# Reordering one block's projections and moving small work between engines in a macaron FFN–attention–FFN kernel

## The chip, the cores and the metric

The kernel runs on one core of a Trainium2 chip. The core has five instruction queues that run side by side: TensorE (PE: matmuls and transposes, results in PSUM), VectorE (DVE), ScalarE (ACT), GpSimd (POOL) and SyncE (SP, which issues the DMAs here). They are tied together by semaphores. The metric is the device time of one execution in microseconds (us); a kernel is run several times and the median stands for it.

## What is computed

`x` has 4 sequences of 2048 rows of 256 values, in float32. Three stages, each added to `x`:

```python
x = x + 0.5 * ffn(layernorm(x), w_up, w_down)
x = x + attn(layernorm(x), Wq, Wk, Wv, Wo)
x = x + 0.5 * ffn(layernorm(x), w_up, w_down)
```

The FFN has two linear layers (256 to 1024, exact gelu, 1024 to 256) with ternary weights: `sign(w)` where `|w| > 0.5 * mean(|w|)`, and 0 elsewhere. Ahead of each layer the row is divided by its root mean square. The sums of `|w|` over a whole matrix are the "weight sums" of the change.

The attention has 16 heads of 64. Each block of 128 queries sees the keys of its own block and of its two neighbours (within 127 positions), and 128 side keys of its sequence: side key `g` is the projection of the sum of the 16 normalised rows of group `g`. These sums over groups of 16 rows are the "side sums". The softmax has an extra logit of zero: the denominator is `sum(exp(x - m)) + exp(-m)` with `m = max(max(x), 0)`.

## The kernel before

All of `x` (8192 rows, 64 blocks of 128) stays in SBUF. `build` runs `prepare`, then `ffn_phase` (FFN a, with the weights' preparation), `attention_phase`, and `ffn_phase` again (FFN c). Products that need float32 accuracy are made from two f16 halves: a high half (the value cast to f16, by ACT) and a low half (the rest, by DVE or POOL).

**FFN a.** A tile has 512 rows, 16 tiles in all. `magnitudes` (L398) sums the absolute weights on DVE, per partition, into `absum`. On POOL `constants` ends with an all-reduce over the partitions (L266); `ternary` (L404 to L414) waits for it, makes two thresholds and then the ternary weights, and `turn_weights` (L583) transposes these on PE. The first tile's row scale comes from POOL: `rstd(0)` takes a power (L271) and two small steps (L273, L275), after the all-reduce in POOL's queue; then DVE inverts (L330), `turn(0)` transposes the rows (L525) and the up projection (L540) begins. Beside its FFN, each tile t of 512 rows gets its second layer norm two tiles later: DVE writes the normalised rows in float32 (L378, into the `scratch` buffer), and `side` (L564) multiplies them on PE by `group_one_hot`, 8 float32 matmuls per call, two calls per tile. In 8 of the tiles ACT (L650) and DVE (L454) also split the attention's weights, in 32 chunks; a "chunk tile" below is one of these.

**Attention.** One block after the other, 16 slots per block, one per head. In slot u PE scores head u+4 (4 score banks), DVE takes mask and maximum (L1315), ACT the exponential (L1247); the high half of the probabilities comes from ACT (L1263) or, for every fourth head, DVE (L1327), the low half from POOL (L985); SP transposes both by DMA (L959), and three slots later PE multiplies them by the values (L1108). Between these, each slot has one piece of a projection ("item", L1015), in an order written out by hand in `PIECES`: V1, Q0, XTR (the transpose of the block three ahead, 128 normalised rows) with Q1, K0, K1, OUTP (the output projection of the block before, four pieces: the first two need YT0, the last two YT1), V0. YT1 and YT0 transpose the halves of the attention's result. Projections of two pieces alternate between the two `item_ps` banks: PE may begin an item when the low half of the item two before has been read out. The readout of an item is a copy by ACT (`high`, L1224) and a subtraction by DVE (`low`, L1307), OUTP's an addition to `x` by DVE alone (`add_out`, L1332). Both engines take them at a fixed slot in their own order (`due`), two slots behind the item's last piece. K0 needs the transposed rows of XTR, both halves of them. The denominators (L1365) are an addition of 128x8 on DVE in slots 1 and 9, the reciprocal follows in slots 2 and 10. In the first block of a sequence SK1 and SV1 (side keys and values) are put into the order, in the last one SK0 and SV0.

The lists that the change touches:

```python
V1, Q0, XTR, Q1, K0, YT1, K1, OUTP, YT0, V0 = PLAIN = range(10)
FIRST_ORDER = [SK1, V1, Q0, XTR, Q1, SV1, K0, YT1, K1, OUTP, YT0, V0]
LAST_ORDER = [V1, Q0, XTR, Q1, K0, YT1, K1, SK0, OUTP, YT0, V0, SV0]
PIECES = [[(V1, 0)], [(V1, 1)], [(Q0, 0)], [(Q0, 1)], [(XTR, 0), (Q1, 0)], [(Q1, 1)], [(K0, 0)], [(K0, 1), (YT1, 0)],
          [(K1, 0)], [(K1, 1)], [(OUTP, 0)], [(OUTP, 1)], [(OUTP, 2)], [(OUTP, 3)],
          [(YT0, 0), (V0, 0)], [(V0, 1)]]
```

Of the kernel before, what the change touches and what calls it, by code (L numbers as in the profile page):

```python
# [14 lines left out]
RMAX = bass.bass_isa.ReduceOp.max  # L15
RADD = bass.bass_isa.ReduceOp.add
# [64 lines left out]
def ffn_phase(nc, w, x_in=None, out=None):  # L81
# [4 lines left out]
    with ExitStack() as ctx:  # L86
# [25 lines left out]
        squares = scratch[:, 0:FF]  # L112
# [9 lines left out]
        group32 = sb("group_one_hot32", [P, GPB], F32)  # L122

        if first:
# [6 lines left out]
            absum, absum_all = sb("absum", [P, 2], F32), sb("absum_all", [P, 2], F32)  # L131
# [17 lines left out]
        absum_ready, absum_everywhere = sem("absum_ready"), sem("absum_everywhere")  # L149
# [5 lines left out]
        const_ready, group_ready = sem("const_ready"), sem("group_ready")  # L155
# [82 lines left out]
        def _(pool):  # L238
# [4 lines left out]
            def constants():  # L243
# [43 lines left out]

            if first:
                constants()
            rstd(0)  # L290
            for t in range(NTILE + 1):
                if t >= 1:
                    hidden_rms(t - 1)
                if t + 1 < NTILE:
                    rstd(t + 1)
                if first and t >= 1:
                    rstd_second(t - 1)

        @block.vector
        def _(dve):  # L300
# [99 lines left out]

            def ternary():

                dve.wait_ge(absum_everywhere, 1)
                nc.vector.tensor_scalar(thr[:], absum_all[:], 1.0 / (FF * D), 0.5, ALU.mult,  # L404
                                        ALU.mult).then_inc(tern_step, 1)
                nc.vector.tensor_scalar(neg_thr[:], absum_all[:], 1.0 / (FF * D), -0.5, ALU.mult,
# [54 lines left out]
            nc.vector.tensor_copy(group32[:], w.group16[:]).then_inc(group_ready, 1)  # L461
# [55 lines left out]
        def _(pe):  # L517
# [50 lines left out]
            def turn_weights():  # L568

                pe.wait_ge(consts_ready, 2)  # L570
# [25 lines left out]
            pe.wait_ge(group_ready, 1)  # L596
# [18 lines left out]
        def _(act):  # L615
            def x_hi(p):
# [3 lines left out]
                nc.scalar.activation(xt[HI][p % 2][:], xT_ps[:], ACT.Copy).then_inc(xhi_ready, 1)  # L620

# [35 lines left out]
            for n in STEPS:  # L657
# [3 lines left out]
                if i >= 2 and t + 1 < NTILE:  # L661
                    x_hi(2 * (t + 1) + i - 2)
                if chunk_of(n):
# [3 lines left out]
def attention_phase(nc, w):  # L667
# [23 lines left out]
    V1, Q0, XTR, Q1, K0, YT1, K1, OUTP, YT0, V0 = PLAIN = range(10)  # L691
# [774 lines left out]
```

## Time and profile before

| | us |
|---|---|
| median of 3 runs | 2192.09 (2191.43 to 2194.49) |
| profiled execution | 2187.97 |
| its span in the trace | 2186.2 |
| FFN a, to the attention's first work | 0 to 311 |
| attention | 311 to 1933 |
| FFN c | 1933 to 2186 |

| engine | busy us | share of the span |
|---|---|---|
| PE (matmuls) | 2061.4 | 94% |
| ACT | 1932.2 | 88% |
| DVE | 1886.4 | 86% |
| POOL | 1322.1 | 60% |

The busy time is an average over three stages, and a busy PE is not PE at its peak, since the ends of matmuls are modelled. In a timeline row the columns are the start in us, the duration in us, the engine, the line, the operation, output<-input with its shape, and in brackets the idle time of that engine before it with what ended it. In the view by windows each engine's busy time stands with its number of instructions, then the granted TensorE clock as a share of full speed, then the DMA engines' share.

### The profile page before, as it was taken

To read this page: it belongs to the slowest core of one execution; us is meant where nothing else is said; L and a number is where in the kernel's file an instruction comes from. 1 tells how busy PE (TensorE), PEld (TensorE's weight loads), DVE (VectorE), ACT (ScalarE), POOL (GpSimd) and SP (SyncE) were. 2 spreads that over 40 slices of the span, in tenths; PEclk is the share of its full clock that TensorE was granted. 3 is DMA by queue.
4 is the path that set the end of the run, shared out by engine and by line. 5 is a ranking of instruction groups with operands and counts; after the bars stand their busy time and mean duration, and the time that the engine had idled before them with its cause. 6 is when DMAs were issued, how large, how long until landed. Compare 5 with 4: busy or idle time off the path is not lost. (4 is left out here: it accounts for less than half of the span.)

```text
span 2186.2 us, 77384 instructions
## 1 busy us (share of the span) xinstructions
PE 2061.4 (94%) x30283; PEld 1595.0 (73%) x30283; DVE 1886.4 (86%) x4775; ACT 1932.2 (88%) x4178; POOL 1322.1 (60%) x1295
## 2 busy tenths in 40 slices
PE   4999988999999999999999999999999999979999
PEld 2677767777777777777777777777777777756666
DVE  6999967999899898999888999898888999867776
ACT  4899848999999899999989999999999999969997
POOL 2223315777777677777767777776777777722221
PEclk9999989999999999999999999999999999999999
DMA  6888737999999999999999999999999999958898
GB/s 193 154 163 161 150 68 110 168 176 173 169 173 172 136 172 172 170 170 170 176 146 158 172 171 177 173 171 157 148 171 174 175 171 176 163 91 175 180 179 181
DMA packets 1341580, 355.53 MB, mean 163 GB/s; under 512 B 1321760, under 2 KB 1340192, under 8 KB 1341216
## 3 DMA queue, kind: packets, MB, share of 16 engines
q1 hardware_dynamic: 1341216, 350.59, 100.0%
q8 instruction: 239, 3.92, 0.7%
q14 instruction: 125, 1.02, 0.2%
HBM read 14.68 MB, written 8.39 MB: 11 GB/s over the span
## 5 line engine op out<-in xcount | busy, mean ns | idle before, releaser
L985 POOL TENSOR_TENSOR probs_split<-probs,probs_split 128x512 f16<-128x512 f32 (+1 forms) x1026 | 1149.0, 1133 | 421.0 <-DVE probs_split L1327 297.6
L1315 DVE CUSTOM_DVE_ANT_0 probs<-score_ps,mask,neg_qk_scale 128x512 f32<-128x512 f32 (+1 forms) x1028 | 740.9, 721 | 90.0 <-PE score_ps L1086 88.4
L1247 ACT ACTIVATE probs<-probs,minus_max 128x512 f32<-128x512 f32 (+1 forms) x1027 | 718.6, 700 | 92.6 <-DVE minus_max L1315 86.9
L1108 PEld LDWEIGHTS y_ps<-v_parts,probsT 128*128 128x128 f16 x11904 | 467.0, 98 | 74.6 <-DMA probsT<-probs_split 3.5
L1108 PE MATMUL y_ps<-v_parts,probsT 128*128 128x64 f16 x11904 | 513.7, 193 | 4.0 <-DMA probsT<-probs_split 3.9
L1263 ACT ACTIVATE probs_split<-probs 128x512 f16<-128x512 f32 (+1 forms) x770 | 471.1, 612 | 17.3 <-DMA probsT<-probs_split 3.0
L1083 PE MATMUL score_ps<-k_parts,q_parts 64*128 64x384 f16 (+3 forms) x2604 | 379.9, 286 | 20.7 <-DVE minus_max L1315 17.5
L1086 PE MATMUL score_ps<-k_parts,q_parts 64*128 64x384 f16 (+3 forms) x2604 | 379.9, 286 | 0.0
L1083 PEld LDWEIGHTS score_ps<-k_parts,q_parts 64*128 64x128 f16 x2604 | 195.6, 94 | 138.2 <-DVE minus_max L1315 45.3
L1015 PE MATMUL item_ps<-b_xT,wk_split 128*128 128x128 f16 x3168 | 220.4, 219 | 39.7 <-DVE b_xT L1307 36.1
L1015 PEld LDWEIGHTS item_ps<-b_xT,wk_split 128*128 128x128 f16 x3168 | 180.6, 98 | 62.8 <-DVE b_xT L1307 41.7
L1015 PE MATMUL item_ps<-b_xT,wq_split 128*128 128x128 f16 x3120 | 218.2, 220 | 1.2 <-DVE b_xT L1307 0.9
L1015 PE MATMUL item_ps<-wo_split,yT_parts 128*128 128x256 f16 x1560 | 213.2, 273 | 5.0 <-DVE k_parts L1307 3.5
L1015 PE MATMUL item_ps<-wv_split,b_xT 128*128 128x512 f16 x786 | 212.3, 380 | 0.0
L1086 PEld LDWEIGHTS score_ps<-k_parts,q_parts 64*128 64x128 f16 x2604 | 195.6, 94 | 0.0
L1247 ACT ACTIVATION_READ_ACCUMULATOR probs<-probs,minus_max 128x1 f32 x1027 | 193.1, 188 | 0.0
L1015 PEld LDWEIGHTS item_ps<-b_xT,wq_split 128*128 128x128 f16 x3120 | 178.5, 98 | 18.7 <-issue 14.4
L1015 PEld LDWEIGHTS item_ps<-wo_split,yT_parts 128*128 128x128 f16 x1560 | 134.1, 98 | 34.2 <-issue 14.4
L1307 DVE TENSOR_TENSOR q_parts<-item_ps,q_parts 128x512 f16<-128x512 f32 x130 | 89.9, 692 | 53.6 <-ACT q_parts L1224 53.5
L345 DVE TENSOR_TENSOR h_split_c<-h_c,h_split_c 128x1024 f16<-128x1024 f32 x64 | 78.4, 1225 | 58.2 <-ACT h_split_c L631 57.1
L280 POOL TENSOR_TENSOR h_rms_c<-mean_square_c,pow_exp_c 128x4 f32<-128x4 f32 x16 | 16.6, 1039 | 165.2 <-ACT scratch_c L635 165.2
L286 POOL TENSOR_TENSOR rstd_a<-var_eps_a,pow_exp_a 128x4 f32<-128x4 f32 x16 | 17.9, 1121 | 162.0 <-DVE var_eps_a L369 162.0
(165 smaller groups left out, 3633.1 us busy)
## 6 DMA issues: line engine op xcount, KB each, us to landing
probsT<-probs_split SPq DMA_TRANSPOSE x1025, 3.9
out_x<-x_resident SPq DMA_DIRECT2D x64, 128.0 KB, 2.0
x_resident<-in_L_attn_x SPq DMA_DIRECT2D x56, 128.0 KB, 2.7
h_a<-in_L_ffn_w_up SPq DMA_DIRECT2D x1, 1024.0 KB, 5.8
scratch_a<-in_L_ffn_w_down SPq DMA_DIRECT2D x1, 1024.0 KB, 8.1
x_resident<-in_L_attn_x SPq DMA_DIRECT2D x2, 512.0 KB, 9.4
raw_q_a<-in_L_attn_Wq SPq DMA_DIRECT2D x1, 1024.0 KB, 11.8
raw_k_a<-in_L_attn_Wk SPq DMA_DIRECT2D x1, 1024.0 KB, 11.8
```

The source lines that it names most:

```text
L280: nc.gpsimd.tensor_tensor(h_rms[:], ms[t % 2][:], pow_exp[:, 1], ALU.pow).then_inc(h_rms_step, 1)
L286: nc.gpsimd.tensor_tensor(rstd2[:], var_eps2[:], pow_exp[:, 0], ALU.pow).then_inc(rstd2_ready, 1)
L345: nc.vector.tensor_tensor(h_parts[LO][n % RING_H], h[n % 2], h_parts[HI][n % RING_H], ALU.subtract).then_inc(hlo_ready, 1)
L985: nc.gpsimd.tensor_tensor(parts_of[ring(at, v)][:, LO, low_columns(place_of(at, v))], probs[v % NBUF][:, cols], parts_of[ring(at, v)][:, H ...
L1015: last = nc.tensor.matmul(out, left(k, a), right(k, b), start=(k == 0 and m == 0), stop=(k == n - 1 and m == 2))
L1083: even = nc.tensor.matmul(score_ps[v % NBUF][:, t * P:(t + n) * P], qs[0:DH, j % 2, q_part, cols], kr[0:DH, slot:slot + n, k_part, cols], ...
L1086: odd = nc.tensor.matmul(score_ps[v % NBUF + 1][:, t * P:(t + n) * P], qs[DH:P, j % 2, q_part, cols], kr[DH:P, slot:slot + n, k_part, cols ...
L1108: last = nc.tensor.matmul(out, pt[ring(at, v)][:, low * a + t, :], vr[:, slot, b, h * DH:(h + 1) * DH], start=(n == 0), stop=(n == len(pas ...
L1247: nc.scalar.activation(probs[v % NBUF][:, cols], probs[v % NBUF][:, cols], ACT.Exp, bias=bias[:, j % 2, h:h + 1], scale=-1.0, accum_out=su ...
L1263: nc.scalar.activation(parts_of[ring(at, v)][:, HI, cols], probs[v % NBUF][:, cols], ACT.Copy).then_inc(phi_done[v % 4], 1)
L1307: nc.vector.tensor_tensor(dst, src, hi, ALU.subtract).then_inc(lo_done, 1)
L1315: nc.vector.tensor_tensor_reduce(out=probs[v % NBUF][:, cols], in0=score_ps[v % NBUF][:, cols], in1=mask_of(at, v), scale=w.neg_qk_scale[: ...
```

## The change

It does four things, in the FFN a and the attention; FFN c runs the same code without the steps marked `first`.

1. **Weight sums spread by TensorE.** POOL's all-reduce goes. PE transposes `absum` (128x2), DVE sums the two rows and puts the sums on a 2x2 diagonal, PE multiplies a matrix of ones by it, and DVE reads the thresholds out of PSUM.
2. **Side sums from f16 halves.** ACT makes a high half of the normalised rows (128x512, two per tile, `second_high`), POOL the low half (`second_low`), and `side` has 16 f16 matmuls in place of 8 float32 ones. The float32 copy of the group matrix goes; the `squares` buffer becomes bf16 to make room.
3. **Denominators on GpSimd.** The addition moves from DVE's slots 1 and 9 to POOL's slots 6 and 14; DVE's reciprocal waits for POOL instead of for its own step.
4. **Order and banks of the attention's items.** OUTP's first two pieces take slots 6 and 7, K0 slots 8 and 9, OUTP's last two slots 10 and 11, K1 slots 12 and 13. Each kind of item has one fixed bank.

```diff
-                pool.wait_ge(absum_ready, 2)
-                nc.gpsimd.partition_all_reduce(absum_all[:], absum[:], P, RADD).then_inc(absum_everywhere, 1)
...
+            def second_low(p):
+                pool.wait_ge(xn2hi_ready, p + 1)
+                nc.gpsimd.tensor_tensor(xn2_parts[LO][p % 2], xn2[p % 2], xn2_parts[HI][p % 2],
+                                        ALU.subtract).then_inc(xn2lo_ready, 1)
...
                 if t + 1 < NTILE:
                     rstd(t + 1)
-                if first and t >= 1:
+                if first and t >= 2:
+                    second_low(2 * (t - 2))
+                    second_low(2 * (t - 2) + 1)
+                if first and 1 <= t <= NTILE:
                     rstd_second(t - 1)
...
+            def sum_magnitudes():
+
+                dve.wait_ge(absum_turned, 1)
+                step_of(nc.vector.tensor_reduce(absum_all[:], g_bank[0:2, 0:P], AX_X, ALU.add))
+                nc.vector.tensor_scalar(diagonal2[:], w.ident32[0:2, 0:2], absum_all[:], None,
+                                        ALU.mult).then_inc(absum_summed, 1)
...
                 t, half = divmod(p, 2)
-                pe.wait_ge(xn2_ready, 2 * p + 2)
+                pe.wait_ge(xn2lo_ready, p + 1)
...
-                        last = nc.tensor.matmul(g_ps[:, k, c * GPB:(c + 1) * GPB], xn2[half][:, c % 2, k * P:(k + 1) * P],
-                                                group32[:], start=True, stop=True)
+                        for s in (HI, LO):
+                            last = nc.tensor.matmul(g_ps[:, k, c * GPB:(c + 1) * GPB],
+                                                    xn2_parts[s][half][:, c % 2, k * P:(k + 1) * P], w.group16[:],
+                                                    start=(s == HI), stop=(s == LO))
...
+                pe.wait_ge(absum_ready, 2)
+                nc.tensor.transpose(g_bank[0:2, 0:P], absum[:], w.ident32[:]).then_inc(absum_turned, 1)
+                pe.wait_ge(absum_summed, 1)
+                nc.tensor.matmul(g_bank[:, P:P + 2], ones4[0:2, :], diagonal2[:], start=True,
+                                 stop=True).then_inc(absum_everywhere, 1)
...
+            def second_high(p):
+                act.wait_ge(xn2_ready, 2 * p + 2)
+                if p >= 2:
+                    act.wait_ge(side_done, p - 1)
+                nc.scalar.activation(xn2_parts[HI][p % 2], xn2[p % 2], ACT.Copy).then_inc(xn2hi_ready, 1)
...
-    V1, Q0, XTR, Q1, K0, YT1, K1, OUTP, YT0, V0 = PLAIN = range(10)
+    V1, Q0, XTR, Q1, YT1, K0, OUTP, K1, YT0, V0 = PLAIN = range(10)
     SK0, SK1, SV0, SV1 = range(10, 14)
-    FIRST_ORDER = [SK1, V1, Q0, XTR, Q1, SV1, K0, YT1, K1, OUTP, YT0, V0]
-    LAST_ORDER = [V1, Q0, XTR, Q1, K0, YT1, K1, SK0, OUTP, YT0, V0, SV0]
+    FIRST_ORDER = [SK1, V1, Q0, XTR, Q1, SV1, YT1, K0, OUTP, K1, YT0, V0]
+    LAST_ORDER = [V1, Q0, XTR, Q1, YT1, K0, SK0, OUTP, K1, YT0, V0, SV0]
+    BANK_OF = {V1: 0, Q0: 1, Q1: 0, K0: 0, OUTP: 1, K1: 0, V0: 1, SK1: 1, SV1: 1, SK0: 0, SV0: 0}
...
-    PIECES = [[(V1, 0)], [(V1, 1)], [(Q0, 0)], [(Q0, 1)], [(XTR, 0), (Q1, 0)], [(Q1, 1)], [(K0, 0)], [(K0, 1), (YT1, 0)],
-              [(K1, 0)], [(K1, 1)], [(OUTP, 0)], [(OUTP, 1)], [(OUTP, 2)], [(OUTP, 3)],
+    PIECES = [[(V1, 0)], [(V1, 1)], [(Q0, 0)], [(Q0, 1)], [(XTR, 0), (Q1, 0)], [(Q1, 1)], [(OUTP, 0)], [(OUTP, 1), (YT1, 0)],
+              [(K0, 0)], [(K0, 1)], [(OUTP, 2)], [(OUTP, 3)], [(K1, 0)], [(K1, 1)],
               [(YT0, 0), (V0, 0)], [(V0, 1)]]
...
-                banked = [n for n in range(at) if order[n] not in TURNS]
-                before = sum(n >= len(prefix) for n in banked) if j >= 0 else -1
-                return bank_of_item(len([k for k in PRE_ORDER if k not in TURNS]) + before), at - banked[-2]
+                same = [n for n in range(at) if order[n] not in TURNS and BANK_OF[order[n]] == BANK_OF[kind]]
+                return item_ps[BANK_OF[kind]], at - same[-1] if same else None
...
+                    if h in (6, 14):
+                        denominators(at, u + 1)
...
-                    if h in (1, 9):
-                        denominators(at, u - 2)
                     if h in (2, 10):
-                        invert_denominators()
+                        invert_denominators(at, u - 3)
```

## Rows read from the trace of the kernel before

**Rows 1.** Busy time by windows: start:end, length, engines, clock, DMA share.

```profile
149.80:166.20 16.40, 16.40 (x123) 11.90 (x122) 16.15 (x46) 14.90 (x23) 5.28 (x7) 1.00 0.90 161
248.20:264.60 16.40, 16.40 (x122) 11.91 (x122) 14.67 (x42) 13.47 (x19) 5.13 (x7) 1.00 0.71 141
864.20:877.40 13.20, 12.54 (x258) 11.19 (x255) 11.04 (x30) 12.10 (x30) 9.26 (x9) 1.00 1.17 170
877.40:888.66 11.26, 10.98 (x149) 7.16 (x148) 11.04 (x28) 11.06 (x26) 9.37 (x10) 1.00 1.14 176
```

**Rows 2.** Waits in the attention: engine, line, releaser: us in total, times, longest.

```profile
DVE probs L1315 <- PE score_ps L1086: 88.4, 76, 2.1
ACT probs L1247 <- DVE minus_max L1315: 86.9, 199, 1.3
...
PE item_ps L1015 <- DVE b_xT L1307: 37.1, 59, 0.9
```

**Rows 3.** Timeline of the start, all engines.

```profile
15.19 0.41 POOL L266 PARTITION_ALL_REDUCE absum_all_a<-absum_a  x1 [10.49 <-issue]
15.63 0.17 DVE L404 TENSOR_SCALAR thr_a<-absum_all_a 128x2 f32<-128x2 f32 x1 [1.90 <-POOL absum_all_a L266]
...
24.73 1.07 PE L583 MATMUL y_ps_a<-ident,h_split_a 128*128 128x128 f16 x8 [0.35 <-ACT w_down_ternary_T L645]
...
26.15 1.68 POOL L271 TENSOR_TENSOR pow_out_a<-pow_in_a,pow_exp_a 128x8 f32<-128x8 f32 x1 [10.55 <-issue]
...
29.37 0.88 PE L525 MATMUL xT_ps_a<-ident,x_normed_a 128*128 128x128 f32 x3 [3.57 <-DVE x_normed_a L334]
```

**Rows 4.** Groups by form in the FFN a: line, operation, count, busy us, mean ns.

```profile
L454 DVE SCALAR_TENSOR_TENSOR wk_split<-raw_k_a,inv_a,wk_split 128x256 f16<-128x256 f32 x8 | 3.8, 477 | 0.0
...
L432 DVE TENSOR_REDUCE wmax_all_a<-g_ps_a 4x1 f32<-4x128 f32 x1 | 0.3, 272 | 0.0
```

**Rows 5.** Timeline of one call of `side` in the FFN a, PE.

```profile
161.19 0.96 PE L564 MATMUL g_ps_a<-group_one_hot_a,scratch_a 128*128 128x8 f32 x8
...
162.01 0.38 PE L540 MATMUL h_ps_a<-w_up_ternary_T,xTh_a 128*128 128x512 f16 x1
```

**Rows 6.** Groups by form in the attention, POOL and ACT.

```profile
L985 POOL TENSOR_TENSOR probs_split<-probs,probs_split 128x512 f16<-128x512 f32 x896 | 1030.9, 1164 | 328.4 <-DVE probs_split L1327 251.5 <-ACT probs_split L1263 77.0
...
L1263 ACT ACTIVATE probs_split<-probs 128x512 f16<-128x512 f32 x672 | 420.2, 625 | 14.3 <-DMA probsT<-probs_split 1.7
```

**Rows 7.** Three DVE lines: count, duration in ns min/median/max, first and last start.

```profile
L334 DVE TENSOR_SCALAR x_normed_a<-x_resident,mean_var_a,in_scale_a x64: 401/406/415, 28.8 to 274.2; 128x256 f32<-128x256 f32 x64
```

```profile
L1356 DVE TENSOR_SCALAR b_x_normed<-x_resident,b_mean_var,b_rstd x67: 411/1023/1037, 314.3 to 1922.4; 128x256 f32<-128x256 f32 x67
```

```profile
L1365 DVE TENSOR_TENSOR denominator<-prob_sums,extra_logit x129: 155/675/789, 344.3 to 1926.4; 128x8 f32<-128x8 f32 x129
```

**Rows 8.** Timeline of one block of the attention, PE, slots 5 to 7.

```profile
869.75 0.51 PE L1108 MATMUL y_ps<-v_parts,probsT 128*128 128x64 f16 x12
870.92 0.83 PE L1015 MATMUL item_ps<-b_xT,wk_split 128*128 128x128 f16 x12 [0.66 <-DVE b_xT L1307]
871.59 0.51 PE L1108 MATMUL y_ps<-v_parts,probsT 128*128 128x64 f16 x12
871.94 0.83 PE L1015 MATMUL item_ps<-b_xT,wk_split 128*128 128x128 f16 x12
```

**Rows 9.** Timeline of the same block, ACT and DVE.

```profile
874.27 0.57 ACT L1224 ACTIVATE k_parts<-item_ps 128x512 f16<-128x512 f32 x1
...
877.39 0.72 ACT L1247 ACTIVATE probs<-probs,minus_max 128x512 f32<-128x512 f32 x1 [0.69 <-DVE minus_max L1315]
...
883.68 0.48 DVE L1332 SCALAR_TENSOR_TENSOR x_resident<-item_ps,vo_scale,x_resident 128x256 f32<-128x256 f32 x1
```

**Rows 10.** Timeline in the first block of a sequence, DVE and PE.

```profile
1144.91 0.69 DVE L1307 TENSOR_TENSOR v_parts<-item_ps,v_parts 128x512 f16<-128x512 f32 x1
```

```profile
1144.89 0.84 PE L1015 MATMUL item_ps<-b_xT,wk_split 128*128 128x128 f16 x12 [0.39 <-DVE q_parts L1307]
```

More of the change, by code:

```diff
@@ L111, in ffn_phase @@
         scratch = sb("scratch", [P, 2 * FF], F32)
-        squares = scratch[:, 0:FF]
+        squares = scratch[:, 0:FF // 2].bitcast(BF16)
+        xn2_high = scratch[:, FF // 2:FF].bitcast(F16)
+        xn2_low = [sb(f"x_normed2l{b}", [P, 2 * D], F16) for b in range(2 if first else 0)]
+        xn2_parts = [[xn2_high[:, b * 2 * D:(b + 1) * 2 * D].rearrange("p (c d) -> p c d", c=2) for b in range(2)],
+                     [t[:].rearrange("p (c d) -> p c d", c=2) for t in xn2_low]]
         xn2 = [scratch[:, FF + b * 2 * D:FF + (b + 1) * 2 * D].rearrange("p (c d) -> p c d", c=2) for b in range(2)]
@@ L290, in _ @@
             rstd(0)
-            for t in range(NTILE + 1):
-                if t >= 1:
+            for t in range(NTILE + (2 if first else 1)):
+                if 1 <= t <= NTILE:
                     hidden_rms(t - 1)
@@ L662, in _ @@
                     x_hi(2 * (t + 1) + i - 2)
+                if first and i in (1, 2) and 2 <= t < NTILE + 2:
+                    second_high(2 * (t - 2) + i - 1)
                 if chunk_of(n):
@@ L703, in attention_phase @@
     FIRST_SIDE = {0: SK1, 5: SV1}
-    LAST_SIDE = {9: SK0, 15: SV0}
+    LAST_SIDE = {10: SK0, 15: SV0}
     TURNS = (XTR, YT1, YT0)
@@ L849, in __init__ @@
                 self.his = PRE_ITEMS + 4 * BATCH + (NI - 1) * NBLK
[L851 to L853 removed]
         def pre_bank(index):
             return y_ps[0] if PRE_ORDER[index] == XTR else \
[L857 removed]
+                item_ps[(sum(k not in TURNS for k in PRE_ORDER[index:]) - 1) % 2]
         def side_item(at, j, h):
@@ L986, in split_low, with denominators @@
                                         parts_of[ring(at, v)][:, HI, cols], ALU.subtract).then_inc(plo_done.sem, 1)
+            def denominators(at, v):
+                j, h = divmod(v, H)
+                eight = slice(h - 7, h + 1)
+                extra_done.wait(pool, at.halves + 2 * j + half(v))
+                nc.gpsimd.tensor_tensor(denom[:], sums[:, j % 2, eight], extra[:, j % 2, eight],
+                                        ALU.add).then_inc(denom_done.sem, 1)
             def body(at, b):
@@ L1003, in _ @@
             start = At(0, 0)
+            pool.wait_ge(cleared, CLEARED)
+            denominators(start, -1)
             for v in range(SPLIT_AHEAD):
@@ L1357, in normalise_x, with invert_denominators @@
                                         ALU.mult).then_inc(xn_done, 1)
-            def denominators(at, v):
-                j, h = divmod(v, H)
-                eight = slice(h - 7, h + 1)
-                extra_done.wait(dve, at.halves + 2 * j + half(v))
-                mark(nc.vector.tensor_tensor(denom[:], sums[:, j % 2, eight], extra[:, j % 2, eight], ALU.add))
-            def invert_denominators():
-                step_done()
+            def invert_denominators(at, v):
+                denom_done.wait(dve, at.halves + 2 * (v // H) + half(v))
                 mark(nc.vector.reciprocal(rden[:], denom[:]))
@@ L1431, in _ @@
             count["base"], count["n"] = before + PER_ROUND * BATCH * ROUNDS, 0
-            denominators(end, -1)
-            invert_denominators()
+            invert_denominators(end, -1)
             normalise_y(end, -1, end.items)
```

27 lines of the change are left out of this document (12 added, 15 removed).

## The prediction

> **What bounds the kernel now.** I read the stages apart, first by the busy time in windows, then by waits, then one block row by row. In the FFN a, PE is busy for the whole of both windows of one tile [rows 1]: that stage is PE's, and what PE is spared counts, up to the next engine. In a chunk tile that is DVE, 16.15 of 16.40 us, with ACT at 14.90; in the other tile DVE has 14.67 and ACT 13.47. FFN c holds nothing of the change but one cast that goes.
>
> In the attention no engine is full over a block. The two windows of one block show why the mean misleads: from 877.40 to 888.66 ACT is busy 11.06 and DVE 11.04 of 11.26 us, while from 864.20 to 877.40 ACT has 12.10, DVE 11.04 and PE 12.54 of 13.20 [rows 1]. The first stretch holds the wait that the change is after: PE comes to K0 and waits for the low half of XTR, 37.1 us in 59 blocks [rows 2]. In this block it is 0.66 us of idle; from start to start it is more, 869.75 to 870.92 is 1.17 us where the next pair takes 871.94 - 871.59 = 0.35, so 0.82 [rows 8]. It goes on: DVE waits for the scores behind it (88.4 us in all), ACT's exponentials for DVE's maximum (86.9) [rows 2], the largest of these in the block 0.69 us at 877.39 [rows 9].
>
> **The change part by part.**
>
> *Weight sums.* Before, DVE is idle for 1.90 us until the all-reduce has ended, and the thresholds come at 15.63 [rows 3]. So DVE had its own work done at 13.73. The new way puts two small DVE steps ahead of that work, priced by the reduction of 4x128 at 0.27 [rows 4], so 0.5, and waits for one transpose and one product, some 0.4: thresholds at about 14.6, 1.0 earlier. The ternary steps and the transposes hang on them, so the last transposes, 24.73 + 1.07 = 25.80, end at 24.8. The first tile's transposes start at 29.37, held by POOL's power, which starts at 26.15 after 10.55 us of idle that nothing else explains, behind the all-reduce, which had 10.49 [rows 3]. Without the all-reduce I take both pauses as gone. Then POOL is done long before 24.8, and the first tile follows the weights: 29.37 - 24.8 = 4.5 us gained. If a pause before the power stays, it begins when the power's input is there: 13.73 + 10.55 + 1.68 + 1.54 (from the power's end to the transposes now, 29.37 - 27.83) = 27.5, a gain of 1.9. Bounds: 1.0 (only the thresholds) to 5.3 (the steps between transposes and up projection close up as well). Taken: -4.5.
>
> *Side sums.* One call takes PE 162.01 - 161.19 = 0.82 us for 8 float32 products [rows 5]. The new call has 16 f16 products of 8 columns. The nearest row is twelve f16 products of 64 columns in 0.35 us, 29 ns each [rows 8], so 16 in 0.47, and 8 float32 ones give 0.82: a gain of 0.35, or some 0.47 should narrower ones be quicker still; bounds 0 and 0.6, and 0.37 is taken. Two calls per tile: 0.75. ACT gets two copies per tile at 0.625 [rows 6]: 14.90 + 1.25 = 16.15 in a chunk tile, 13.47 + 1.25 = 14.72 otherwise. The 32 chunks (8 of each of four weights [rows 4]) at 4 a tile make 8 chunk tiles; there DVE and ACT at 16.15 stand in PE's way, so I count nothing. Of the 16 tiles, the first two have no side sums yet (they come two tiles later) and 8 have chunks, so 6 are left: 6 x 0.75 = 4.5 gained. The last call now goes over ACT and POOL before PE, 0.62 + 1.16 [rows 6], of which shorter products give back most: +0.2. Sum -4.3.
>
> What speaks against it is POOL's part, two subtractions per tile at 1.16 us [rows 6]. A DVE operation of one form takes 406 ns in the FFN a, where POOL has little, and 1023 in the attention (least 411), where POOL subtracts; the addition of 128x8 takes 155 at its shortest and 675 mostly [rows 7]. So DVE stands while POOL subtracts, for up to 0.6 here. The Trainium skill, "SBUF — State Buffer", section "SBUF: two separate sides", has the rule: the port pair that VectorE and GpSimd share is an exclusive lock for the whole instruction, and the loser blocks fully. The pairs of durations agree. By that rule the FFN a would lose up to the whole of a subtraction in each tile; that is a rival below, priced from rows alone. If no collision takes place, the sum above holds.
>
> *Denominators.* DVE is spared twice 0.675 per block [rows 7]. POOL gets two steps of 128x8, which at DVE's 0.155 and a few tenths on POOL fit into its idle time (9.26 of 13.20 busy [rows 1]). The reciprocal comes four slots behind, so I see no new wait; who is queued behind it on DVE if POOL were late is the mask and maximum of the next head. I count nothing, because DVE's relief lies in its idle stretch; its worth is that DVE doesn't take the place of ACT below.
>
> *Order of the items.* OUTP's pieces don't need XTR, so the 0.82 in slot 6 goes, if the bank is free: Q0's low half has long been read. The first stretch shrinks by 0.82 at most (ACT keeps 12.10 - 0.57 of work there, K0's copy [rows 9] having left). K1's copy and subtraction move into the second stretch, where both engines are full: ACT 11.06 + 0.57 = 11.63, DVE 11.04 + 0.69 (a subtraction of this form [rows 10]) = 11.73 against 11.26 now. With the 0.22 of idle that DVE keeps there now the stretch takes 11.95, 0.69 longer. Net per block 0.69 - 0.82 = -0.13. Bounds: the whole 0.82 gained (ACT and DVE catch up in the first stretch, where they now have over 1 us of idle), or a loss of 0.35: OUTP's addition, 0.48 [rows 9], moves two slots forward among full engines, and the low half of K0, which the next block's scores in slot 12 read, ends later than before; 0.69 + 0.48 - 0.82. I take -0.13, nearest to the row of the full stretch: 59 x -0.13 = -7.7.
>
> *Ends of sequences.* With one bank per kind, OUTP in a first block waits for SV1's low half, 1144.91 to 1145.60, where K0 began at 1144.89 [rows 10]: +0.7. In a last block SK0 sits between K0 and the scores: +0.2, an estimate. Four sequences: +3.6.
>
> *FFN c:* one cast less, -0.1.
>
> Sum: -4.5 - 4.3 - 7.7 + 3.6 - 0.1 = -13.0. The profiled execution took 2187.97, so 2175.0; the median of the runs, 2192.09, lies 4.1 higher, so **2179.1 us**. Own range, with attention from -0.35 to +0.06 per block: 2166 to 2190.
>
> **The rivals.**
>
> *The stall is gained whole.* PE's 0.82 comes back in all 59 blocks, because ACT and DVE have slack in the first stretch, and the exponentials run three heads ahead, so that they can use it. -48.4 in place of -7.7: 2138. For it: PE has the longest busy time of the three over the block (12.54 + 10.98 against ACT's 12.10 + 11.06 [rows 1]), and DVE loses 1.35 us of work. Against it: the second stretch has no room for K1's readout, and ACT alone at 23.16 us plus a copying pause is hardly shorter than PE.
>
> *Slower: the second stretch decides.* K1's readout and OUTP's addition lengthen the chain from maximum to exponential there by 0.69 + 0.48, more than the first stretch gives back, +0.35 per block, 59 x 0.35 = +20.7 in place of -7.7: 2207.5. It decides from the point where ACT or DVE waits in slots 12 to 15 for longer than 0.82 us more than now. For it: both engines at 98% there [rows 1]; against it: DVE's denominators are gone from both sides of that stretch.
>
> *POOL holds DVE in the FFN a.* Each tile's first subtraction meets DVE's normalising steps. In 8 chunk tiles DVE's 16.15 + 1.16 = 17.31 passes PE's 16.40 [rows 1, 6]: +7.3; in the other 6 the gain falls to 0.57 each, 3.4. +3.9 in place of -4.3: 2187.3.
>
> *The change doesn't do what it says:* PE passes K0's slot and waits instead in slot 12, for K0's low half. That is the start of the slower rival, and in its mild form within the forecast's range.
>
> **How the numbers follow.** A measurement of this kernel can tell about 0.2%, 4.4 us, from no change: faster means below 2187.7, slower above 2196.5. Chances: forecast 0.52, stall gained whole or nearly (2138 to 2160) 0.20, slower rival 0.15, POOL holding DVE 0.13. Faster: 0.45 of the forecast, 0.20, and 0.05 of the last, 0.70. Same: 0.06 of the forecast, 0.06 of the last, 0.02 of the slower one, 0.14. Slower: 0.13, 0.02 and 0.01, 0.16. The range takes in the whole stall nearly to its end and most of the slower rival: 2140 to 2203.
>
> **What would show it.** Start: the power on POOL without ten microseconds of idle, the first tile's transposes near 24.8. FFN a: a call of `side` near 0.4 us, tiles without chunks near 15.5 to 15.7, chunk tiles at 16.2 to 16.4; DVE's normalising steps at 406 ns, or some near 1 us if POOL holds them. Attention: no wait of PE for `b_xT` at K0; the block 0.13 shorter by the forecast, 0.82 with the stall gained whole, 0.35 longer by the slower rival; ACT's and DVE's idle time in slots 10 to 15 tells which. I am wrong if the period moves by more than 0.3, or if the start gives less than 2.

## The result, and the profile after

The changed kernel takes 2185.17 us (median of 15 runs, 2180.03 to 2189.61), the kernel before 2190.68 in the same comparison (15 runs, 2188.41 to 2194.49). The ratio is 0.9976, 95% interval 0.9967 to 0.9984: 5.3 us faster. The direction was forecast, the size was not: the forecast was 13.0 us, 2.5 times as much.

The profiled execution of the changed kernel has a span of 2183.8 us, 2.4 less than that of before. It divides as follows. The start, in the timeline of all engines:

```profile
11.81 0.37 PE L591 MATMUL g_ps_a<-ident,absum_a 128*2 128x128 f32 x1 [11.81 <-DVE absum_a L408]
12.30 0.28 DVE L414 TENSOR_REDUCE absum_all_a<-g_ps_a 2x1 f32<-2x128 f32 x1 [0.64 <-PE g_ps_a L591]
12.61 0.22 DVE L415 TENSOR_SCALAR diagonal_a<-ident,absum_all_a 2x2 f32<-2x2 f32 x1
12.89 0.58 PE L593 MATMUL g_ps_a<-diagonal_a,ones_a 2*128 2x2 f32 x2 [0.70 <-DVE diagonal_a L415]
...
14.73 0.15 DVE L421 TENSOR_SCALAR thr_a<-g_ps_a 128x2 f32<-128x2 f32 x1
...
14.91 1.67 POOL L273 TENSOR_TENSOR pow_out_a<-pow_in_a,pow_exp_a 128x8 f32<-128x8 f32 x1 [10.49 <-DVE pow_in_a L333]
...
24.68 1.06 PE L542 MATMUL xT_ps_a<-ident,x_normed_a 128*128 128x128 f32 x4
```

The thresholds come at 14.73 (before: 15.63 [rows 3]), the power on POOL at 14.91, released by its input at that moment, and the first tile's transposes at 24.68 in place of 29.37. That is 4.69 us. The borders of the attention, PE's timeline of the kernel before and then of the changed one:

```profile
314.80 0.48 PE L1041 MATMUL y_ps<-ident,b_x_normed 128*128 128x128 f32 x1 [3.96 <-DVE b_x_normed L1356]
...
1938.78 0.45 PE L525 MATMUL xT_ps_c<-ident,x_normed_c 128*128 128x128 f32 x1 [6.24 <-DVE x_normed_c L334]
```

```profile
308.81 0.48 PE L1080 MATMUL y_ps<-ident,b_x_normed 128*128 128x128 f32 x1 [3.96 <-DVE b_x_normed L1395]
...
1936.11 0.48 PE L542 MATMUL xT_ps_c<-ident,x_normed_c 128*128 128x128 f32 x1 [6.07 <-DVE x_normed_c L344]
```

From the first transposes to the attention, FFN a takes 308.81 - 24.68 = 284.13 us, before 314.80 - 29.37 = 285.43: a gain of 1.30. The attention takes 1627.30 against 1623.98: 3.32 longer. FFN c is 0.3 longer. Sum: -4.69 - 1.30 + 3.32 + 0.3 = -2.4. Of the 3.32, 1.29 us lie in the very last output projection. Its 24 products take 2.78 us from 1929.76 in the kernel before, where the granted clock is 1.00 (2.4 GHz), and 4.07 us from 1925.97 in the changed kernel, where it is 0.67 over 1926 to 1930, part of it at the lower level of 1.2 GHz. PE had been idle for 1.50 us just ahead of them in both.

**FFN a.** Two windows of one tile each (a chunk tile and one without chunks), then POOL's and DVE's timeline in a chunk tile, then the group of one DVE line in 35 to 290 us:

```profile
142.20:159.20 17.00, 15.53 (x121) 10.55 (x120) 16.76 (x46) 15.70 (x26) 8.14 (x8) 1.00 0.80 154
242.40:257.90 15.50, 15.38 (x121) 10.56 (x120) 15.25 (x42) 14.41 (x22) 7.86 (x8) 1.00 0.92 163
```

```profile
149.76 1.67 POOL L273 TENSOR_TENSOR pow_out_a<-pow_in_a,pow_exp_a 128x8 f32<-128x8 f32 x1 [0.89 <-DVE pow_in_a L333]
...
159.85 1.16 POOL L292 TENSOR_TENSOR x_normed2l_a<-scratch_a 128x512 f16<-128x512 f32 x1 [2.63 <-ACT scratch_a L649]
166.79 1.67 POOL L273 TENSOR_TENSOR pow_out_a<-pow_in_a,pow_exp_a 128x8 f32<-128x8 f32 x1 [0.89 <-DVE pow_in_a L333]
...
172.46 1.80 POOL L292 TENSOR_TENSOR x_normed2l_a<-scratch_a 128x512 f16<-128x512 f32 x1 [2.87 <-ACT scratch_a L649]
```

```profile
172.02 1.22 DVE L355 TENSOR_TENSOR h_split_a<-h_a,h_split_a 128x1024 f16<-128x1024 f32 x1
173.16 1.57 DVE L344 TENSOR_SCALAR x_normed_a<-x_resident,mean_var_a,in_scale_a 128x256 f32<-128x256 f32 x2
174.65 0.72 DVE L388 TENSOR_SCALAR scratch_a<-x_resident,mean_var_a,rstd_a 128x256 f32<-128x256 f32 x2
```

```profile
L344 DVE TENSOR_SCALAR x_normed_a<-x_resident,mean_var_a,in_scale_a 128x256 f32<-128x256 f32 x60 | 32.0, 575 | 0.5
```

PE is no longer full in a chunk tile, DVE is: 16.76 of 17.00 us, where it had 16.15 of 16.40 [rows 1]. The power comes once per tile, so a chunk tile lasts 166.79 - 149.76 = 17.03 us, 0.63 more than the tile of [rows 1]. Seven tiles in a row last 17.02 to 17.04, where the kernel before has 16.37 to 16.40. The added DVE time stands at 173.16: two normalising steps take 1.57 where the same form takes 0.72 at 174.65 (one of the two takes 1.25, the other 0.40), while POOL's subtraction runs until 174.26. That subtraction too is slowed, 1.80 in place of 1.16; DVE's step of 172.02, with two inputs in SBUF, had started before it. The other subtraction, at 159.85, takes 1.16; beside it DVE runs steps with an input in PSUM (L367, L349). PE also waits for the slowed subtraction, 1.3 us once per chunk tile, but DVE, nearly full, waits for nothing in such a tile. In the tile without chunks PE is full again, 15.38 of 15.50.

**Attention.** The waits, from 300 to 2030 us (the changed kernel, then one line of the kernel before):

```profile
ACT probs L1286 <- DVE minus_max L1354: 86.8, 252, 1.3
DVE k_parts L1346 <- ACT k_parts L1263: 80.0, 138, 1.6
...
DVE probs L1354 <- PE score_ps L1125: 48.3, 78, 2.6
...
PE score_ps L1122 <- DVE k_parts L1346: 20.8, 48, 1.4
...
PE y_ps L1147 <- DMA probsT<-probs_split: 14.6, 35, 1.1
...
PE item_ps L1054 <- DVE b_xT L1346: 1.2, 2, 0.9
```

```profile
PE y_ps L1108 <- DMA probsT<-probs_split: 3.9, 10, 0.8
```

PE's wait at K0 is gone, 37.1 us in 59 blocks [rows 2] to 1.2 in 2. But PE has a new wait on the same chain: in slot 12 its scores for the next block wait for K0's low half, 20.8 us in 48 blocks, where the kernel before has 1.4 us in one. That low half waits in turn for ACT's copy of K0 (DVE's timeline of the changed kernel; DVE's waits for ACT's copies of keys were 6.6 us before and are 80.0):

```profile
401.48 0.69 DVE L1346 TENSOR_TENSOR k_parts<-item_ps,k_parts 128x512 f16<-128x512 f32 x1 [0.69 <-ACT k_parts L1263]
```

ACT's waits for the maximum stay: 86.8 us against 86.9. And a wait grew that no row ahead of the prediction has: PE for transposed probabilities, 14.6 us in 35 places against 3.9 in 10. The output addition comes once per block, so its starts give the block's length; of the changed kernel (DVE's timeline), and then the block after that of [rows 9] in the kernel before:

```profile
404.10 0.48 DVE L1371 SCALAR_TENSOR_TENSOR x_resident<-item_ps,vo_scale,x_resident 128x256 f32<-128x256 f32 x1
...
428.69 0.48 DVE L1371 SCALAR_TENSOR_TENSOR x_resident<-item_ps,vo_scale,x_resident 128x256 f32<-128x256 f32 x1
...
454.34 0.48 DVE L1371 SCALAR_TENSOR_TENSOR x_resident<-item_ps,vo_scale,x_resident 128x256 f32<-128x256 f32 x1
```

```profile
908.37 0.48 DVE L1332 SCALAR_TENSOR_TENSOR x_resident<-item_ps,vo_scale,x_resident 128x256 f32<-128x256 f32 x1
```

A plain block takes 428.69 - 404.10 = 24.59 us, before 908.37 - 883.68 = 24.69 [rows 9]. The next one takes 25.65, and in it PE waits for transposes (PE's timeline of the changed kernel):

```profile
430.53 0.52 PE L1147 MATMUL y_ps<-v_parts,probsT 128*128 128x64 f16 x12 [0.33 <-DMA probsT<-probs_split]
...
432.20 0.52 PE L1147 MATMUL y_ps<-v_parts,probsT 128*128 128x64 f16 x12 [0.50 <-DMA probsT<-probs_split]
```

### The profile page after: what moved, and what is told of

Read it like the earlier page. It is cut to its first block and busy times, and to the rows that moved or that the text cites. A ratio compares the mean times of both kernels' runs of the same rounds, so it can differ in the third digit from the quotient of the medians.

```text
span 2183.8 us, 77479 instructions
## 1 busy us (share of the span) xinstructions
PE 2045.1 (94%) x30286; PEld 1566.4 (72%) x30286; DVE 1795.9 (82%) x4646; ACT 1938.7 (89%) x4210; POOL 1393.7 (64%) x1455
## 5 line engine op out<-in xcount | busy, mean ns | idle before, releaser
L1286 ACT ACTIVATE probs<-probs,minus_max 128x512 f32<-128x512 f32 (+1 forms) x1027 | 719.1, 700 | 93.1 <-DVE minus_max L1354 86.8
L1354 DVE CUSTOM_DVE_ANT_0 probs<-score_ps,mask,neg_qk_scale 128x512 f32<-128x512 f32 (+1 forms) x1028 | 732.5, 721 | 48.6 <-PE score_ps L1125 48.3
L1147 PE MATMUL y_ps<-v_parts,probsT 128*128 128x64 f16 x11904 | 514.1, 193 | 16.9 <-DMA probsT<-probs_split 14.6
L1122 PE MATMUL score_ps<-k_parts,q_parts 64*128 64x384 f16 (+3 forms) x2604 | 378.3, 286 | 41.6 <-DVE k_parts L1346 20.8
L1346 DVE TENSOR_TENSOR k_parts<-item_ps,k_parts 128x512 f16<-128x512 f32 x141 | 97.4, 691 | 80.1 <-ACT k_parts L1263 80.0
L1346 DVE TENSOR_TENSOR v_parts<-item_ps,v_parts 128x512 f16<-128x512 f32 x140 | 96.3, 690 | 67.1 <-ACT v_parts L1263 66.6
```

The lines of the kernel that those rows point to most:

```text
L1122: even = nc.tensor.matmul(score_ps[v % NBUF][:, t * P:(t + n) * P], qs[0:DH, j % 2, q_part, cols], kr[0:DH, slot:slot + n, k_part, cols], ...
L1147: last = nc.tensor.matmul(out, pt[ring(at, v)][:, low * a + t, :], vr[:, slot, b, h * DH:(h + 1) * DH], start=(n == 0), stop=(n == len(pas ...
L1286: nc.scalar.activation(probs[v % NBUF][:, cols], probs[v % NBUF][:, cols], ACT.Exp, bias=bias[:, j % 2, h:h + 1], scale=-1.0, accum_out=su ...
L1346: nc.vector.tensor_tensor(dst, src, hi, ALU.subtract).then_inc(lo_done, 1)
L1354: nc.vector.tensor_tensor_reduce(out=probs[v % NBUF][:, cols], in0=score_ps[v % NBUF][:, cols], in1=mask_of(at, v), scale=w.neg_qk_scale[: ...
```

## The experiments

The theory after the two traces has three parts: POOL's subtraction holds DVE in the chunk tiles; the new order gains 0.1 us per plain block and gives it back to transposed probabilities that come late; the plain block hardly shrinks because VectorE and ScalarE wait for each other in turn.

**The two halves of the change.** First the attention alone (order, banks, denominators), then the FFN a alone, each on the kernel before. The first has this edit and those of the denominators and banks, the second the rest of the diff:

```diff
-    V1, Q0, XTR, Q1, K0, YT1, K1, OUTP, YT0, V0 = PLAIN = range(10)
+    V1, Q0, XTR, Q1, YT1, K0, OUTP, K1, YT0, V0 = PLAIN = range(10)
```

> The kernel before with the attention's part of the change alone: order and banks of the items, denominators on GpSimd. FFN a as before. Theory (from the two traces): the plain block is 0.09 us shorter, but transposed probabilities that come late hold PE some 40 times, and with the ends of sequences the attention is 3 us longer: about 2194 against 2190.7. Rival: the long blocks in the profiled execution are chance, and the attention gains the 4 us of the forecast: about 2186.7. In the trace: by the theory PE waits for transposed probabilities for 10 to 20 us in all (before: 3.9), by the rival for under 6.

> The kernel before with the FFN a's part alone: weight sums spread by TensorE, side sums from f16 halves. Attention as before. Theory: the start gives 4.9 us and the FFN a another 1.3, so about 2184.5 against 2190.7, as fast as the whole change or a little faster. Rival: the attention carries the gain and the FFN a gives back in its chunk tiles what the start gained: 2190 or more. In the trace: chunk tiles at 17.03 us, the others at 15.47.

Measured: attention alone 2192.59 us, ratio to the kernel before 1.0004 (0.9995 to 1.0013); FFN a alone 2186.46, ratio 0.9975 (0.9965 to 0.9986), as much as the whole change. So the attention's part, forecast at -4.1 us, is worth nothing that can be told from zero: neither the 3 us longer of the first run's theory nor the 4 us shorter of its rival. Of the waits for transposes, in the same view (attention alone, then FFN a alone, which has the old order):

```profile
PE y_ps L1116 <- DMA probsT<-probs_split: 14.3, 32, 1.2
```

```profile
PE y_ps L1139 <- DMA probsT<-probs_split: 10.8, 21, 1.3
```

The first is as expected. The second shows that the old order has them as well, more in this execution than in the one profiled before.

**POOL's subtraction cut down.** On the changed kernel:

```diff
-                nc.gpsimd.tensor_tensor(xn2_parts[LO][p % 2], xn2[p % 2], xn2_parts[HI][p % 2],
-                                        ALU.subtract).then_inc(xn2lo_ready, 1)
+                few = slice(0, 8)
+                nc.gpsimd.tensor_tensor(xn2_parts[LO][p % 2][:, :, few], xn2[p % 2][:, :, few],
+                                        xn2_parts[HI][p % 2][:, :, few], ALU.subtract).then_inc(xn2lo_ready, 1)
```

> The changed kernel with GpSimd's low half of the side sums cut to 8 of each 256 columns (the rest of the low half stays zero, so the side sums lose their low part), so that GpSimd is done in a fraction of a microsecond. Everything else issues the same instructions. Theory: GpSimd's subtraction holds VectorE in the chunk tiles; the second pair of normalising steps (L344 of the changed kernel, 618 ns in the mean there) falls to 406, a chunk tile from 17.03 to 16.2 or 16.3 us, and eight to ten of them make 5 to 8 us: about 2178. Rival: ScalarE's two more copies, or the order in which they stand, set the 17.03; the tile and the time stay within 1 us: about 2185.

Measured: 2176.08 us, ratio 0.9933 (0.9919 to 0.9946), some 9 us less than the changed kernel by the two ratios, and a little more than the 5 to 8 expected. A window of one chunk tile, and the group of the same DVE line:

```profile
149.80:166.00 16.20, 15.56 (x122) 10.56 (x120) 15.96 (x46) 15.73 (x25) 6.25 (x8) 1.00 0.95 161
```

```profile
L349 DVE TENSOR_SCALAR x_normed_a<-x_resident,mean_var_a,in_scale_a 128x256 f32<-128x256 f32 x60 | 21.9, 407 | 0.5
```

The normalising step is back from 575 to 407 ns, DVE's work in a tile from 16.76 to 15.96, and ACT's two more copies are still there (15.73). The rival, ACT or the order, falls. The Trainium skill, "SBUF — State Buffer", section "SBUF: two separate sides", says that VectorE and GpSimd share a pair of ports under an exclusive lock: whichever starts first holds it for its whole instruction, and the other is blocked. The trace agrees: the first normalising step is held up by 0.85 us, until the subtraction is about done, and the second takes 0.40 again.

**Denominators back on VectorE.** On the changed kernel:

```diff
-                    if h in (6, 14):
-                        denominators(at, u + 1)
...
+                    if h in (1, 9):
+                        denominators(at, u - 2)
```

> The changed kernel with the denominators back on VectorE, in slots 1 and 9; the new order and banks and the FFN a stay. Forecast's view: they lie in VectorE's idle time, the block stays at 24.60 us and the time at 2185, within 2 us. Rival: in the new order VectorE stands between maximum and exponential in just these slots, and twice 0.6 us come back into the block in part or whole: 24.9 to 25.8 us, 2200 to 2260.

Measured: 2187.24 us, ratio 0.9989 (0.9978 to 0.9999). The plain block stays at 24.61, but the time from a sequence's first output addition to its second does not (this kernel's DVE timeline, and the changed kernel's):

```profile
354.40 0.48 DVE L1359 SCALAR_TENSOR_TENSOR x_resident<-item_ps,vo_scale,x_resident 128x256 f32<-128x256 f32 x1
...
379.48 0.48 DVE L1359 SCALAR_TENSOR_TENSOR x_resident<-item_ps,vo_scale,x_resident 128x256 f32<-128x256 f32 x1
```

```profile
354.95 0.48 DVE L1371 SCALAR_TENSOR_TENSOR x_resident<-item_ps,vo_scale,x_resident 128x256 f32<-128x256 f32 x1
...
379.48 0.48 DVE L1371 SCALAR_TENSOR_TENSOR x_resident<-item_ps,vo_scale,x_resident 128x256 f32<-128x256 f32 x1
```

25.08 against 24.53, in four sequences 2.2 us. The forecast's view holds for the plain block, and the rival's tens of microseconds are not there; the move is worth some 2 us at places where it was not looked for. The intervals of the two kernels overlap, so the timing alone does not prove it.

**Side sums' halves at another time.** On the changed kernel:

```diff
-                if first and i in (1, 2) and 2 <= t < NTILE + 2:
-                    second_high(2 * (t - 2) + i - 1)
+                if first and i == 2 and 2 <= t < NTILE + 2:
+                    second_high(2 * (t - 2))
+                    second_high(2 * (t - 2) + 1)
...
-                if first and i >= 2 and 2 <= t < NTILE + 2:
-                    side(2 * (t - 2) + i - 2)
+                if first and i == 3 and 2 <= t < NTILE + 2:
+                    side(2 * (t - 2))
...
+                if first and i == 0 and 3 <= t < NTILE + 3:
+                    side(2 * (t - 3) + 1)
```

> The changed kernel with the side sums' halves made later: ScalarE's two high copies both stand behind step 2 of a tile's four, TensorE's two calls of `side` in step 3 and at the head of the next step 0. GpSimd's two subtractions then fall where VectorE works from PSUM or on statistics. Full computation. Theory (GpSimd's lock on VectorE): the normalising steps keep 406 ns, a chunk tile takes 16.2 to 16.4 us in place of 17.03, about 2178. Rival: the subtraction meets another step of VectorE (the low half of the hidden layer, 1.2 us) or TensorE waits for it; 16.8 to 17.1 us per chunk tile, 2183 to 2186.

Measured: 2181.03 us, ratio 0.9960 (0.9946 to 0.9975). The same work on all engines, with POOL's subtractions beside other steps of DVE; the window of one chunk tile is as short as with the subtraction cut down. A tile without chunks takes 15.64 us, 0.17 more than in the changed kernel. The tile is as the theory has it, the time 3 us above its 2178.

```profile
149.80:166.00 16.20, 15.46 (x122) 10.67 (x120) 15.96 (x46) 15.81 (x25) 8.00 (x8) 1.00 0.82 163
```

**Readouts behind the next maximum.** On the changed kernel, VectorE alone (with the side keys' slot left out, where the scores need them at once):

```diff
                     largest(at, u + SCORE_AHEAD)
-                    for n, kind in due(at, u):
+                    for n, kind in [] if side_keys else due_next(at, u):
                         item(at, n, kind)
```

> The changed kernel with VectorE's part of each item's readout (low halves, output addition) taken behind the next slot's maximum in place of its own slot's; ScalarE's part and TensorE's order stay. Full computation. Theory: in the plain block of 24.60 us no engine is full, and ScalarE's 1.4 us of waits for the maximum come from VectorE waiting for ScalarE's high copy just before; one slot of distance breaks this, ScalarE's waits fall under 0.6 us and the block to 23.8 to 24.2: 2140 to 2160. Rival: TensorE's waits for a bank or for the low half of K0 take their place, the block stays at 24.5 to 24.7 or grows: 2183 or more.

Measured: 2179.68 us, ratio 0.9955 (0.9940 to 0.9971). Waits and the starts of three blocks:

```profile
ACT probs L1292 <- DVE minus_max L1360: 46.0, 126, 1.4
...
ACT probs_split L1308 <- DMA probsT<-probs_split: 36.8, 62, 1.7
...
PE y_ps L1153 <- DMA probsT<-probs_split: 21.0, 43, 1.1
```

```profile
379.46 0.48 DVE L1377 SCALAR_TENSOR_TENSOR x_resident<-item_ps,vo_scale,x_resident 128x256 f32<-128x256 f32 x1
...
403.32 0.48 DVE L1377 SCALAR_TENSOR_TENSOR x_resident<-item_ps,vo_scale,x_resident 128x256 f32<-128x256 f32 x1
...
427.22 0.48 DVE L1377 SCALAR_TENSOR_TENSOR x_resident<-item_ps,vo_scale,x_resident 128x256 f32<-128x256 f32 x1
```

ACT's waits for the maximum fall by half, and these two blocks take 23.86 and 23.90 us, 0.7 less than the plain block of the changed kernel: the place of VectorE's readouts was what held it. Three waits go with the edit, ACT's for the maximum, DVE's for ACT's copies of keys (80.0 to 4.5 us) and PE's for K0's low half (20.8 to 4.0); which of them counts is not separated. The time is 20 us above the theory's, and the middle block is 24.4. Transposes are late more often: PE's waits for them grow to 21.0 us, and ACT's waits before it may overwrite probabilities that a transpose still reads grow from 7.0 to 36.8. Neither theory nor rival has this size.

**Values one slot later.** On the changed kernel:

```diff
-    SCORE_AHEAD, EXP_AHEAD, SPLIT_AHEAD, TURN_AHEAD, PV_LAG = 4, 3, 2, 1, 3
+    SCORE_AHEAD, EXP_AHEAD, SPLIT_AHEAD, TURN_AHEAD, PV_LAG = 4, 3, 2, 1, 4
...
-    XTR_SLOT = 4
+    XTR_SLOT = 5
...
-                    if h in (3, 11):
+                    if h in (4, 12):
```

> The changed kernel with the products with the values one slot later (four slots behind the head in place of three; XTR moves from slot 4 to 5, the division from slots 3 and 11 to 4 and 12, to fit). Full computation. Theory: the long blocks come from transposed probabilities that land after TensorE wants them; with 1.5 us more in hand TensorE's waits for them fall from some 15 us to under 2, no block is long by 0.5 us or more, and the attention gains some 5 us: 2179 to 2182. Rival: the long blocks have another cause that only shows there: they stay, and so does the time, 2184 to 2187.

Measured: 2266.51 us, ratio 1.0355 (1.0338 to 1.0371). No wait for transposes is left in the trace, and with them the long blocks are gone: all plain blocks take 25.95 to 25.98, as 640.48 - 614.52 here. That half of the theory holds. The other half is wrong by 85 us: the plain block itself is 1.36 longer, with ACT's waits for the maximum doubled.

```profile
614.52 0.48 DVE L1372 SCALAR_TENSOR_TENSOR x_resident<-item_ps,vo_scale,x_resident 128x256 f32<-128x256 f32 x1
...
640.48 0.48 DVE L1372 SCALAR_TENSOR_TENSOR x_resident<-item_ps,vo_scale,x_resident 128x256 f32<-128x256 f32 x1
```

```profile
ACT probs L1287 <- DVE minus_max L1355: 173.5, 264, 1.3
```

**Combinations.** Sides' halves and readouts later; then these with the values later; then, in place of that, only the values of every fourth head behind the next scores:

```diff
                             scores(at, u + SCORE_AHEAD + pair)
+                        values(at, u - PV_LAG - 1)
...
-                    values(at, u - PV_LAG)
+                    if u % NBUF != NBUF - 1:
+                        values(at, u - PV_LAG)
```

> Both edits of the two kernels before last: side sums' halves later, and the low halves behind the next slot's maximum. Full computation. They lie in different stages, so the two differences should add: by the two theories about 2135 to 2153, by the two rivals 2183 or more.

> Three edits together on the changed kernel: side sums' halves later, VectorE's readouts behind the next slot's maximum, and the products with the values four slots behind. Full computation. With the readouts later the best blocks take 23.9 us, and most others are long because transposed probabilities come late. Theory: the later products take these waits away, and what they cost alone (1.36 us per block: VectorE's division and XTR's readout between maximum and exponential) is gone as the readouts no longer stand there; blocks of 23.9 to 24.2, about 2145 to 2165. Rival: the division in slots 4 and 12 costs the same in any arrangement: blocks of 25.0 to 25.3, above 2220.

> Side sums' halves and VectorE's readouts later, and the values of every fourth head (0, 4, 8, 12) taken behind the next pair of scores, 1.3 us later; all other steps where they were. Full computation. These heads had about half of TensorE's waits for transposed probabilities. Theory: half of the waits goes, the middle block falls from 24.39 to about 24.1 us and the whole to 2160 to 2168 (without this edit 2175). Rival: the scores, the division or the next readout wait instead, 2173 or more.

Measured: 2175.15 us, ratio 0.9935 (0.9917 to 0.9952); 2207.98, ratio 1.0067 (1.0055 to 1.0080); 2176.43, ratio 0.9927 (0.9913 to 0.9941). The first and the third beat both kernels. In the first the two differences add, each as measured alone; the time lies between what the theories (2135 to 2153) and the rivals (2183 or more) gave. In the second no transposes are late, and the plain blocks take 25.03 to 25.07 us: the rival's forecast of the block (25.0 to 25.3) holds, its time (above 2220) does not. Later values thus lengthen the block in either arrangement; that VectorE's division does it is argued and not shown, as PE has a new wait there too, 33.0 us in 64 places for the output addition to free its bank. In the third PE still waits 20.5 us for transposes, of other heads, against 25.4 in the first, so the theory's half did not go, and the time is the rival's (2173 or more). ACT's waits for transposes more than double there, from 40.4 us in the first:

```profile
ACT probs_split L1314 <- DMA probsT<-probs_split: 92.0, 126, 1.9
```

**The same edit alone on the changed kernel.**

> The changed kernel with that one edit of TensorE's order alone: the values of heads 0, 4, 8 and 12 behind the next pair of scores. Full computation. Theory: the plain block stays at 24.60, TensorE's waits for transposed probabilities fall from some 15 us to 8 or less and the number of long blocks to half: 2181 to 2183. Rival: the waits don't make the long blocks, 2184 to 2187; or the scores ahead of the values hold the other values up, 2190 and more.

Measured: 2186.30 us, ratio 0.9971 (0.9958 to 0.9984). PE's waits go, from 14.6 us to 1.3, and the attention of the profiled execution is as short as before, 1932.04 - 308.66 = 1623.38 us against the changed kernel's 1627.30:

```profile
ACT probs_split L1305 <- DMA probsT<-probs_split: 3.8, 8, 1.0
...
PE y_ps L1147 <- DMA probsT<-probs_split: 1.3, 4, 0.5
```

```profile
308.66 0.48 PE L1080 MATMUL y_ps<-ident,b_x_normed 128*128 128x128 f32 x1 [3.96 <-DVE b_x_normed L1398]
...
1932.04 0.47 PE L542 MATMUL xT_ps_c<-ident,x_normed_c 128*128 128x128 f32 x1 [6.08 <-DVE x_normed_c L344]
```

Of these 3.9 us, 1.3 are the last output projection, which takes 2.78 us here. Plain blocks more than 0.15 us longer than the others fall from eight to four, and in each of the four ACT or PE still waits for a transpose. The time does not follow: 2186.30 is in the rival's range (2184 to 2187), and the ratio lies 0.0005 below the changed kernel's, within both intervals. The price of the late transposes over many executions is not settled by this.

**Denominators alone on the kernel before.**

> The kernel before with the denominators on GpSimd alone; order, banks and FFN a as before. It asks two things. What the denominators are worth in the old order: the forecast says nothing, since they lie in VectorE's idle time (the block at 24.69, about 2190); the rival, from the run with the denominators back on VectorE, is 2 to 4 us less. And how often TensorE waits for transposed probabilities in the old order, which the traces of it so far give as 11 times and 30 times, the new order's as 34 to 43: if the new order causes the late ones, 10 to 30 here; if they are chance or come from the denominators' move, 34 or more.

Measured: 2191.53 us, ratio 0.9990 (0.9982 to 0.9999), with the plain block at 24.69: about 2 us, as in the other direction. The place found there is not the place here, since the time from a sequence's first output addition to its second stays at 24.77. The waits for transposes are 11.2 us in 24 places:

```profile
PE y_ps L1120 <- DMA probsT<-probs_split: 11.2, 24, 1.1
```

The old order thus has 3.9, 10.8 and 11.2 us of them in three executions, the new one 14.6, 14.3, 17.2, 16.0 and 15.1 (changed kernel, attention alone, subtraction cut, denominators back, sides later). The new order has more in each of its executions, but the one profiled before the prediction was at the low end for the old order. And more waiting does not mean a longer attention. Between the two PE lines used above it takes 1623.98, 1631.74 and 1627.40 us in the three executions of the old order, and 1627.30, 1628.38, 1627.00 and 1628.19 in four of the new (without the one with the denominators back). What the long plain blocks have above the others adds up to 1.4, 5.5 and 6.0 us in the old order and to 5.6, 1.9, 4.3 and 4.5 in the new. So both orders lose time to late transposes, and the theory's second part, that the new order gives its gain back to them, is not shown: the kernel before had its shortest attention in just the execution that the theory came from.

## Why the prediction was right or wrong

The forecast was 13.0 us faster, and 5.3 were measured. By its own terms:

- **Weight sums, -4.5: right.** 4.69, and by the chain that was named: thresholds 14.73 (forecast 14.6), first transposes 24.68 (24.8), and POOL's power starts as soon as its input is there.
- **Side sums, -4.3: wrong in its chunk tiles.** The gain of PE in the other tiles is there, and larger (15.47 us, forecast 15.65). The step that failed is "there DVE and ACT at 16.15 stand in PE's way, so I count nothing": it counts DVE without POOL's subtraction on it. A chunk tile takes 17.03, not 16.40; the two normalising steps that meet the subtraction take 0.85 longer, and the cut and the moved subtraction both give 16.20. The seven tiles in a row lose 4.5 us, which leaves 1.30 of the 4.3. The forecast had this as a rival, at 13% and 17.31 us per tile, and [rows 7] showed the pair of durations.
- **Order of the items, -7.7: the stall goes as forecast, the term is mis-sized.** Of the 0.82 at K0 only 0.09 to 0.10 is left as gain (24.69 to 24.59 or 24.60), where 0.13 was forecast. It holds for the 48 plain blocks and not for 59, which makes some -4.3 us. The forecast lets K1's readout alone take the 0.82 back. The trace has a second wait besides, PE's for K0's low half in slot 12, 20.8 us in all, and the run with VectorE's readouts behind the next maximum shows that their place held the block, by 0.7 us.
- **Ends of sequences, +3.6: about right.** Where no transpose is late, the two times between output additions across a sequence's end go from 24.42 to 24.47 and from 23.66 to 24.54, +0.9 per sequence as forecast; the two after them shrink by 0.1 and 0.2. By these terms, without late transposes, the attention would be some 2 us shorter, an estimate from the times between output additions.
- **What remains open.** The attention alone is measured at +0.9 us, with an interval of -1.1 to +2.8, in place of -4.1. The forecast has no term for transposes that come late, and they lengthen the plain blocks by 1.4 to 6.0 us in the executions of either order. Whether the new order has more to pay is not settled.
- **Denominators, counted at nothing: right for the plain block,** too low by some 2 us in two timings, which in the new order lie between a sequence's first two output additions.
- **The rivals.** Neither the stall gained whole (23.9) nor the slower second stretch (25.0) came. "POOL holds DVE" came in part; that 2185.17 lies near its 2187.3 is luck, as it leaves the attention at -4.1. "PE passes K0's slot and waits instead in slot 12" came in its mild form.

## What to carry to other kernels

An operation moved to GpSimd can have a price on VectorE: before it is counted as hidden, look which of VectorE's steps it will run beside. Here it cost 0.85 us beside a step from SBUF to SBUF and nothing beside those with an input in PSUM. A wait that is taken out at one place can come back where the same chain ends next: follow the late result to its next reader, here from K0's low half to the scores of slot 12, before counting the stall as gain. Where two engines read out the same result one after the other, one slot of distance between them was worth more here (0.7 us per block at best) than moving the result (0.1). And one trace of each kernel is not enough to put a price on waits that vary from one execution to the next.

## What the runs showed of the hardware that had not been expected

VectorE and GpSimd held each other up in turn, by who came first: in the same tile VectorE's step of 172.02 stretched POOL's subtraction from 1.16 to 1.80 us, and then the subtraction stretched VectorE's next step from 0.40 to 1.25. With VectorE's two-input step followed by steps from PSUM (side sums' halves later) only GpSimd paid: two subtractions took 2.83 us in a chunk tile and 2.28 in one without chunks, and VectorE's steps kept their times.
